# Message layer of a GNN stack: one-hot sums as float32r matmuls over a high part and a rest

**Profiler page.** One profiled execution on the slowest core, in us unless ns is written; L12 is line 12 of the kernel. 1 busy time (PEld: TensorE's weight loads), 2 busy tenths in 40 slices (PEclk: granted clock), 3 DMA queues, 4 the chain that ended last, 5 costly groups with the idle time before them and its releaser, 6 DMA issues. The chain is left out here.

```text
span 4374.2 us, 55232 instructions
## 1 busy us (share of the span) xinstructions
PE 2370.3 (54%) x16327; PEld 1671.1 (38%) x16328; DVE 1715.1 (39%) x3403; ACT 576.1 (13%) x943; POOL 1584.0 (36%) x1593
## 2 busy tenths in 40 slices
PE   4766666899998899322122232134244454454455
PEld 1111111799998777212122222133123333233332
DVE  6777777633334533211111121123134444434463
ACT  0111222400000400000000000000011111111120
POOL 0000000000000000367676777661756666666640
PEclk9667777799999899655555555555566676666675
DMA  0000000000000000222122222211222222222220
GB/s 22 0 0 0 0 0 0 3 2 2 2 2 1 4 1 1 68 63 74 57 71 69 67 78 71 59 52 49 82 68 76 76 77 76 78 73 76 76 56 11
DMA packets 107959, 179.54 MB, mean 41 GB/s; under 512 B 41059, under 2 KB 69272, under 8 KB 107770
## 3 DMA queue, kind: packets, MB, share of 16 engines
q0 software_dynamic: 62720, 115.71, 9.5%
q1 hardware_dynamic: 45050, 61.19, 4.2%
HBM read 171.98 MB, written 4.80 MB: 40 GB/s over the span
## 5 line engine op out<-in xcount | busy, mean ns | idle before, releaser
L996 POOL DMA_INDIRECT gate_rows<-first_rows,gate_src_i x784 | 778.4, 993 | 440.5 <-issue 232.5
L780 POOL DMA_INDIRECT msg_rows<-h_rows,msg_src_i x784 | 791.2, 1009 | 345.1 <-issue 235.0
L868 PE MATMUL msg_sums<-msg_onehot,msg_rows 128*96 128x64 f32 x1584 | 276.5, 369 | 881.8 <-DVE msg_onehot L827 602.0
L770 POOL IOTA msg_iota<- 128x3189 f32 x1 | 2.8, 2802 | 1787.7 <-POOLq L581 1787.7
L868 PEld LDWEIGHTS msg_sums<-msg_onehot,msg_rows 128*96 128x96 f32 x1584 | 260.8, 277 | 897.4 <-issue 897.4
L373 PE MATMUL cnt_sums<-dense_work 128*128 x1096 | 444.4, 499 | 202.1 <-DVE dense_work L322 149.9
L513 PE MATMUL hop_sums<-dense_work,dense_counts 125*128 125x192 f16 x6250 | 522.9, 247 | 16.5 <-DVE dense_t L475 9.0
L513 PEld LDWEIGHTS hop_sums<-dense_work,dense_counts 125*128 125x128 f16 x6250 | 519.7, 98 | 19.6 <-DVE dense_t L475 9.8
L1182 PE MATMUL gate_sums<-gate_onehot,gate_passed 128*97 128x64 f32 x1584 | 217.9, 298 | 508.8 <-DVE gate_onehot L1098 339.8
L1171 PE MATMUL gate_sums<-gate_we,gate_edge 128*128 128x256 f32 (+1 forms) x784 | 382.2, 620 | 148.4 <-issue 122.9
L1062 DVE TENSOR_TENSOR gate_rows<-gate_rows,gate_sums 128x1536 f32<-128x1536 f32 x98 | 171.6, 1751 | 664.2 <-remote 463.3
(11 more groups left out here) (217 smaller groups left out, 2077.0 us busy)
## 6 DMA issues: line engine op xcount, KB each, us to landing
msg_edge<-edges SPq DMA_DIRECT2D x98, 384.0 KB
msg_rows<-h_rows,msg_src_i POOLq DMA_INDIRECT x784
gate_edge<-edges SPq DMA_DIRECT2D x98, 128.0 KB
gate_rows<-first_rows,gate_src_i POOLq DMA_INDIRECT x784
first_rows<-gate_first SPq DMA_DIRECT2D x6, 375.0 KB
all_x<-x SPq DMA_DIRECT2D x1, 1171.9 KB
h_rows<-all_h SPq DMA_DIRECT2D x1, 1171.9 KB
out<-all_x SPq DMA_DIRECT2D x1, 1171.9 KB
```

Source lines behind the costliest of these rows:

```text
L780: nc.gpsimd.indirect_dma_start(out=rows[:, r, k, :], out_offset=None, in_=table, in_offset=bass.IndirectOffsetOnAxis(ap=src_i[:, at:at + 1 ...
L868: last = nc.tensor.matmul(sums[0:D, 0, 0:SPAN], rows[:, group % RING, k, :], onehot[:, k, :], start=(k == 0), stop=(k == GT - 1))
L996: nc.gpsimd.indirect_dma_start(out=rows[:, r, k, :], out_offset=None, in_=table, in_offset=bass.IndirectOffsetOnAxis(ap=src_i[:, at:at + 1 ...
```

**Old kernel.**

| | us |
|---|---|
| time, median of 3 (lowest to highest) | 4375.42 (4374.66 to 4376.49) |
| profiled execution, its own time | 4375.94 |
| its span | 4374.2 |
| first gather of the message layer | 1814.4 |
| last step's matmuls of the message layer | 2957.1 |
| busy over the span: TensorE / VectorE / ScalarE / GpSimd | 2370.3 / 1715.1 / 576.1 / 1584.0 |

**Reference program.**

```python
src = edge_index[0]
dst = edge_index[1]
msg = jax.nn.relu(x[src] + edge_attr)
aggr = jax.ops.segment_sum(msg, dst, num_segments=x.shape[0])
h = x + aggr
h = jax.nn.relu(h @ W1 + b1) @ W2 + b2
return x + jax.nn.relu(h)
```

**Patch.** The ReLU now writes, in float32r, a "high" part into a separate triple buffer `parts`, and a new VectorE pass (`split_rows`) writes the rest, max(rows, 0) - high, beside it, after which the ring slot is free (`split`). The one-hot rows are the matmul's weights and the two parts, 192 columns, move past them; the result has nodes as partitions. VectorE then adds the two halves into `whole` (`collect`), TensorE transposes it (`turn_total`), and VectorE adds the transposed tile to `aggT` (`add_turned`). Collect and add of a step are done ahead of the one-hot of later ones: in the turn that adds edges of group t, VectorE splits and builds the one-hot of group t-1, adds the turned sum of two steps before, and collects the sum of one step before.

```diff
--- before.py
+++ after.py
@@ -41,6 +41,7 @@
 GROUPS = [(m, min(4, NT - m)) for m in range(0, NT, 4)]
 
 F32 = mybir.dt.float32
+F32R = mybir.dt.float32r
 F16 = mybir.dt.float16
 BF16 = mybir.dt.bfloat16
 I32 = mybir.dt.int32
@@ -730,7 +731,9 @@
         iota = m.sb("iota", [EP, N + SPAN], F32)
         rows = m.sb("rows", [EP, RING, GT, D], F32)
         edge = m.sb("edge", [EP, RING, GT, D], F32)
-        onehot = m.sb("onehot", [EP, GT, SPAN], F32)
+        onehot = m.sb("onehot", [EP, GT, SPAN], F32R)
+        parts = m.sb("parts", [EP, 3, GT, 2, D], F32R)
+        whole = m.sb("whole", [SPAN, D], F32)
         aggT = m.sb("aggT", [D, N + SPAN], F32)
         t = m.sb("t", [NP, NT, D], F32)
         w1_sb = m.sb("w1", [D, D], F32)
@@ -739,12 +742,15 @@
         b2_sb = m.sb("b2", [NP, D], F32)
         hid = m.sb("hid", [D, 2, 4 * NP], F32)
         sums = m.ps("sums", [128, 8, BANK], F32)
+        total = sums[0:SPAN, 0, 0:2 * D]
+        total_T = sums[0:D, 1, 0:SPAN]
         stored = m.sem("stored"); loaded = m.sem("loaded"); made = m.sem("made"); chain = m.sem("chain")
         turned = m.sem("turned"); turned_out = m.sem("turned_out")
         rows_ready = [m.sem(f"rows_ready{r}") for r in range(RING)]
         edge_ready = [m.sem(f"edge_ready{r}") for r in range(RING)]
-        added = m.sem("added"); sent = m.sem("sent"); group_done = m.sem("group_done")
+        added = m.sem("added"); sent = m.sem("sent"); split = m.sem("split"); parts_free = m.sem("parts_free")
         onehot_ready = m.sem("onehot_ready"); step_summed = m.sem("step_summed"); step_added = m.sem("step_added")
+        collected = m.sem("collected"); step_turned = m.sem("step_turned"); all_summed = m.sem("all_summed"); turning = m.sem("turning")
         hidden = m.sem("hidden"); hidden_out = m.sem("hidden_out")
         mixed = m.sem("mixed"); mixed_out = m.sem("mixed_out")
         root_asked = m.sem("root_asked"); root_done = m.sem("root_done")
@@ -774,7 +780,8 @@
             pool.wait_ge(stored, 16)
             for group in range(NG):
                 r = group % RING
-                pool.wait_ge(group_done, group + 1)
+                if group >= RING:
+                    pool.wait_ge(split, group - RING + 1)
                 for k in range(GT):
                     at = group * GT + k
                     nc.gpsimd.indirect_dma_start(
@@ -792,7 +799,9 @@
             for group in range(NG):
                 r = group % RING
                 act.wait_ge(added, group + 1 + RING)
-                nc.scalar.activation(rows[:, r, :, :], rows[:, r, :, :], ACT.Relu).then_inc(sent, 1)
+                if group >= 3:
+                    act.wait_ge(parts_free, group - 1)
+                nc.scalar.activation(parts[:, group % 3, :, 0, :], rows[:, r, :, :], ACT.Relu).then_inc(sent, 1)
             act.wait_ge(loaded, 96)
             for q, (m0, n) in enumerate(GROUPS):
                 act.wait_ge(hidden, q + 1)
@@ -818,22 +827,58 @@
                 nc.vector.tensor_tensor(rows[:, r, :, :], rows[:, r, :, :], edge[:, r, :, :],
                                         ALU.add).then_inc(added, 1)
 
-            def sum_messages(group):
+            def split_rows(group):
+
+                high, low = (parts[:, group % 3, :, i, :] for i in range(2))
+                dve.wait_ge(sent, group + 1)
+                nc.vector.scalar_tensor_tensor(out=low, in0=rows[:, group % RING, :, :], scalar=0.0, in1=high,
+                                               op0=ALU.max, op1=ALU.subtract).then_inc(split, 1)
+
+            def add_turned(at, nth):
+
+                to = aggT[:, bass.ds(within(nc, at, N), SPAN)]
+                dve.wait_ge(step_added, nth)
+                dve.wait_ge(step_turned, nth)
+                nc.vector.tensor_tensor(to, to, total_T, ALU.add).then_inc(step_added, 1)
+
+            def collect(nth):
+
+                dve.wait_ge(step_summed, nth)
+                dve.wait_ge(step_added, nth + 1)
+                nc.vector.reduce_sum(whole[:, :], total.rearrange("p (i d) -> p d i", i=2), AX).then_inc(collected, 1)
+
+            def make_onehots(group):
                 begin, end, base = group_steps(nc, g, mybir.EngineType.DVE, group)
                 with dve.Fori(begin, end) as step:
+                    nth = dve.snap(step + 1)
+                    add_turned(dve.snap(older), nth)
+                    collect(nth)
                     at = within(nc, base + (step - begin) * SPAN, N)
+                    dve.reg_mov(older, dve.snap(newer))
+                    dve.reg_mov(newer, at)
                     nodes = iota[:, bass.ds(at, SPAN)].unsqueeze(1).to_broadcast([EP, GT, SPAN])
                     targets = dst_f[:, group * GT:(group + 1) * GT].unsqueeze(2).to_broadcast([EP, GT, SPAN])
+                    dve.wait_ge(split, group + 1)
                     nc.vector.tensor_tensor(onehot[:, :, :], nodes, targets, ALU.is_equal).then_inc(onehot_ready, 1)
-                    to = aggT[:, bass.ds(at, SPAN)]
-                    dve.wait_ge(step_added, step + 1)
-                    dve.wait_ge(step_summed, step + 1)
-                    nc.vector.tensor_tensor(to, to, sums[0:D, 0, 0:SPAN], ALU.add).then_inc(step_added, 1)
-                dve.sem_inc(group_done, 1)
-
-            for group in range(NG):
-                add_edges(group)
-                sum_messages(group)
+                dve.sem_inc(parts_free, 1)
+                return end
+
+            older, newer = dve.alloc_register("older"), dve.alloc_register("newer")
+            dve.reg_mov(older, N)
+            dve.reg_mov(newer, N)
+            link(nc.vector.memset(total, 0.0))
+            link(nc.vector.memset(total_T, 0.0))
+            for turn in range(NG + 1):
+                if turn < NG:
+                    add_edges(turn)
+                if turn:
+                    split_rows(turn - 1)
+                    steps = make_onehots(turn - 1)
+            add_turned(dve.snap(older), steps + 1)
+            collect(steps + 1)
+            add_turned(dve.snap(newer), steps + 2)
+            dve.wait_ge(step_added, steps + 3)
+            dve.sem_inc(all_summed, 1)
             for q, (m0, n) in enumerate(GROUPS):
                 v = t[:, m0:m0 + n, :]
                 dve.wait_ge(mixed, q + 1)
@@ -849,8 +894,9 @@
         @block.tensor
         def _(pe):
             pe.sem_inc(added, RING)
-            pe.sem_inc(group_done, RING)
             pe.sem_inc(step_added, 1)
+            pe.sem_inc(step_summed, 1)
+            pe.sem_inc(step_turned, 1)
             for q, (m0, n) in enumerate(GROUPS):
                 if q >= 2:
                     pe.wait_ge(turned_out, q - 1)
@@ -858,17 +904,26 @@
                     last = nc.tensor.transpose(sums[0:D, 4 + q % 2, i * 128:i * 128 + NP], h[:, m0 + i, :],
                                                g["ident"][0:NP, 0:NP])
                 last.then_inc(turned, 1)
+            def turn_total(step):
+
+                nth = pe.snap(step + 1)
+                pe.wait_ge(collected, nth)
+                pe.sem_inc(turning, 1)
+                nc.tensor.transpose(total_T, whole[:, :], g["ident"][0:SPAN, 0:SPAN]).then_inc(step_turned, 1)
+                return nth
+
             for group in range(NG):
                 begin, end, _ = group_steps(nc, g, mybir.EngineType.PE, group)
-                pe.wait_ge(sent, group + 1)
                 with pe.Fori(begin, end) as step:
-                    pe.wait_ge(step_added, step + 1)
-                    pe.wait_ge(onehot_ready, step + 1)
+                    nth = turn_total(step)
+                    pe.wait_ge(onehot_ready, nth)
                     for k in range(GT):
-                        last = nc.tensor.matmul(sums[0:D, 0, 0:SPAN], rows[:, group % RING, k, :], onehot[:, k, :],
+                        last = nc.tensor.matmul(total, onehot[:, k, :],
+                                                parts[:, group % 3, k, :, :].rearrange("p i d -> p (i d)"),
                                                 start=(k == 0), stop=(k == GT - 1))
                     last.then_inc(step_summed, 1)
-            pe.wait_ge(group_done, NG + RING)
+            turn_total(end)
+            pe.wait_ge(all_summed, 1)
             for q, (m0, n) in enumerate(GROUPS):
                 if q >= 2:
                     pe.wait_ge(hidden_out, q - 1)
```

**Forecast.** GpSimd's gather issue was taken as the bound, leaving only 92.1 us of slot waits to win. Sum: 4375 - 38 (waits) + 25 (split) + 3 (drain) = 4365 us, range 4305 to 4440 us.

**Effect.** The edit hardly moved the run time (-0.31%).

The kernel after takes 4364.71 us (median of 26 runs, 4356.43 to 4380.95); the kernel before, timed beside it, 4377.16 us (26 runs, 4365.2 to 4401.14). The ratio is 0.9969, 95% interval 0.9957 to 0.9981. The profiled execution took 4360.3 us, its span is 4358.6 us.

The account below looks back on a forecast made before the run.

Parts of the forecast that it names:

- all three terms of the sum: Message layer: 38 us off for fewer slot waits, 25 us added for the split, 3 us added for the drain.
- What bounds the layer: Message layer: GpSimd's issuing of 784 gathers makes some 1,026 of 1,119 us and stays the same; TensorE is not the limit.
- The waits for a ring slot: GpSimd's 92.1 us of waits for VectorE to return slots: a third to a half, 30 to 45 us, should go.
- The price of the split pass: VectorE's split slows gathers started inside it: nothing to 0.68 us per group, up to 67 us, put at 25 us.
- The end of the layer: Drain after the last gather: the last collect, turn and add lengthen it by about 3 us.
- The strongest way to the other side: Message layer: each split delays one gather, +67 us, waits stay at 92 us; with drain 4445 us; slower given 0.40.

**Why the prediction was right, and where its sum was wrong.**

The forecast time was 4365 us and the measured median is 4364.7 us, and the direction was right. But all three terms of the sum were wrong and cancelled, so the closeness is luck, and the reason for the gain was not the one given.

**The main cause is the form of the matmul.** In float32r a step's eight matmuls leave half as many TensorE rows in the trace (8 matmul rows and 8 weight loads instead of 16 and 16) and take 1.54 us instead of 2.79 us. With only that put into the kernel before, its order of work unchanged, the time fell by a ratio of 0.9948 (0.9935 to 0.9961), where the whole change had 0.9931 (0.9918 to 0.9943) on the same chip. With everything of the change kept but float32 in place of float32r, so that 192 float32 columns move, the kernel was slower than before, 1.0052 (1.0039 to 1.0066). Both runs change the matmuls' time and their number of rows together, so which of the two counts is open. In the old order the form takes VectorE's turn from 5.7 to 4.3 us, by an estimate from these periods some 133 us over 99 steps. Only 12 to 25 us of that reached the start of the dense part (2957.9 and 2971.6 us before, 2946.4 us with it): VectorE now waited 67.5 us for gathered rows, and it was released over 2 us late in 45 steps, where the two profiles of the kernel before have 31 and 34. The Trainium skill, "FP8 and Floating Point Precision", section "TensorE Precision Notes", has true FP32 as four passes through the array. The trace shows two rows per float32 matmul and one per float32r matmul. Eight of 64 columns took 2.79 against 1.46 us, a factor of 1.9; eight of 192 columns took 5.38 against 1.54 us at a granted clock of 0.50, a factor of 3.5. So the traces agree in kind, and in size only roughly and at the wider matmul.

**What bounds the layer: right as a floor, not as what the time hung on.** GpSimd's gather issue, some 1,026 us, was named as the bound, and the layer cannot be shorter. But in the kernel before VectorE never waited for gathered rows after the first group. It set the time itself: from its first add of edges to its last add into `aggT` it took 1131.9 us, of which 899.3 us were idle time before that last kind of add, waiting for sums. With the gathers replaced by plain loads of other rows the program took 3815.8 us, that stretch fell by 567.3 us and the idle time by 567.1 us. So the gathers cost the layer time by making VectorE's releases late, not by coming late themselves. So a shorter step of TensorE and VectorE can gain time although GpSimd is the busier engine. In the kernel after VectorE does wait for rows, 218.4 us in 30 waits, so what is left to win there is less.

**The waits for a ring slot, forecast to fall by 30 to 45 us: too large.** I took it that a VectorE turn of 4.5 us instead of 5.7 would let it catch up and take away a third to a half of GpSimd's 92.1 us of waits. The turn became 2.93 us, as the gaps that I had counted did not occur, and yet the waits fell by 2.9 us in one pair of profiles and 10.3 us in the other (92.1 and 110.8 us before; 76.8 plus one of 12.4, and 100.5 us after). The whole stretch from first to last gather shrank by only 7.7 and 8.2 us. The speed of catching up is not what sets the waits: with float32 matmuls of 192 columns a turn could take as little as 4.04 us, still below 5.7, and the waits were 139.6 us. Nor is the ring too small: with 14 slots in place of 7 the kernel before still waited 113.7 us and was slower (1.0080), and returning the slot late cost nothing (0.9908, against 0.9931 with the early return, measured on another chip). The waits follow from VectorE's late releases. The longest idle time of VectorE was 40.4 us with 16 matmul rows and 16 weight loads a step, and 20.1 us with 8 and 8, but halving it did not visibly halve the waits: that kernel had 96.4 us.

**The price of the split pass, put at 25 us: no cost of it was seen.** I argued from a gather of 1.63 us that starts inside VectorE's add, where others take 0.95 us. The Trainium skill, "SBUF — State Buffer", section "SBUF: two separate sides", has VectorE work with two SBUF inputs and a GpSimd operation that reads SBUF excluding each other on a shared port pair. The traces agree in that gathers which started inside the pass took 17.0 and 21.8 us longer in sum. But the gathers that started inside the add lost 24.5 and 19.1 us in place of 49.8 and 43.1 us, so all gathers together took 787.4 and 784.2 us after, against 791.2 and 785.2 us before. The kernel without the pass was no faster: 4377.6 us at a ratio of 0.9921 (0.9908 to 0.9935). What I missed is that the term's other side, the delays by the add, would shrink.

**The end of the layer, forecast 3 us longer: wrong in sign.** I counted only the added collect, turn and add. But when the last gather is issued, three to five steps are still to be summed, one after another, and each now takes 2.8 us in place of 4.5 to 5.7. From the last gather to the first dense matmul it took 26.2 us before and 18.4 us after, and 33.1 and 15.5 us in the second pair. The rings of 14 show the same from the other side: 13 steps left, 78.9 us. The shorter end is half of the gain up to the dense matmuls in one pair and two thirds in the other.

**The strongest way to the other side** was that each split delays a gather while the waits stay, 4445 us. The waits nearly stayed; the gathers that the split delayed were made up for by those that the add no longer did.

The size of the gain depends on the run and the chip: 12.5 us between medians of 4377.2 and 4364.7 us, but 31 us on a chip where the kernel before took 4406.5 us. One step more left when the gathers end, five instead of four, went with 6.9 us more in the end of the old kernel (33.1 against 26.2 us).

**What to carry to other kernels.**

Before a stage is called bound by the engine that is busiest in it, look whether anyone waits for that engine's results. Here GpSimd was busy or issuing for 1,026 of 1,117 us, and VectorE waited for its rows once; the time hung on VectorE's chain, which the gathers only made slower. Then ask what is still queued when the producer stops: that backlog times the period of the work behind it is on the critical path. A deeper ring makes the backlog longer, and wins nothing, if the consumer is the one held up. And before a contention term is added to a sum, ask which delays of the same kind it replaces, and whether the slowed engine also waits elsewhere.

**What the runs showed of the hardware that was not expected.**

While GpSimd issues gathers, VectorE's wait for TensorE's completion often ends long after the last matmul of the step by the trace (where the profile models the ends of matmuls), and of the hand-overs between engines only this one is hit: ScalarE started at most 0.04 us after VectorE's add, and TensorE at most 0.53 us after the one-hot, in all 98 and 99 cases of the kernel before, but in 31 of its 99 steps VectorE was released over 2 us late. Without gathers none was (at most 0.6 us).

How long a release can be late goes roughly with TensorE's rows per step, matmuls and weight loads together, and with the number of gathers issued meanwhile. A gather is issued every 1.25 us where nothing holds GpSimd up. These are the longest cases of five kernels (where several last equally long, the gathers range over them), the time counted from the step's first matmul to the instruction of VectorE that reads the sum:

| kernel | TensorE rows per step | longest, us | gathers started in it |
|---|---|---|---|
| before | 32 | 40.0 | 28 to 32 |
| before, rings of 14 | 32 | 42.1 | 33 or 34 |
| before, float32r in the old order | 16 | 19.7 | 13 to 16 |
| after | 18 | 24.1 | 18 to 20 |
| after, float32 parts | 34 | 45.8 | 36 |

It looks as if, in the worst case, about one TensorE row completes per gather. The match is rough: two kernels with the same 32 rows differ by 2.1 us, and in one of the cases of 40.0 us GpSimd started only 28 gathers, as it waited for a slot meanwhile. It is a match of numbers and no more: no run changed the gathers' pace, and why other steps in the same stretch complete at once was not found.
